# First attention: the whole mask on TensorE, 64x32 tiles, a head per column group

**Trace summary.** The page is one execution under the profiler, slowest core; times in us unless marked ns, Lnnn a source line. Parts: engine busy times, 40 slices in busy tenths (PEclk is TensorE's granted clock), DMA queues, the critical chain, the costliest instruction groups (busy, mean ns, idle before and its releaser), DMA issues. The chain is left out here.

```text
span 1088.6 us, 28902 instructions; the slowest of 8 cores (1080.2 to 1088.6 us)
## 1 busy us (share of the span) xinstructions
PE 989.8 (91%) x10927; PEld 471.1 (43%) x10927; DVE 884.0 (81%) x3183; ACT 765.5 (70%) x1079; POOL 222.4 (20%) x197
## 2 busy tenths in 40 slices
PE   5978999999999999999999999996574689999967
PEld 3753333333333333333333333335443355656646
DVE  6648888999999999999999999955686777775316
ACT  3554888999999999999999999992342154444432
POOL 1102011211000000000000000000343287888820
PEclk8876888999999999999999999999567599999979
DMA  8793112111111111111111111100800311302010
GB/s 233 222 297 108 21 36 45 44 40 46 26 22 28 24 24 26 23 28 24 23 28 22 26 24 23 17 1 2 290 27 1 75 32 46 72 21 52 2 53 6
DMA packets 81928, 58.85 MB, mean 54 GB/s; under 512 B 45892, under 2 KB 73366, under 8 KB 81405
## 3 DMA queue, kind: packets, MB, share of 16 engines
q1 hardware_dynamic: 79197, 49.13, 18.7%
q10 hardware_dynamic: 2592, 7.87, 1.9%
HBM read 40.77 MB, written 8.57 MB: 45 GB/s over the span
## 5 line engine op out<-in xcount | busy, mean ns | idle before, releaser
L732 ACT ACTIVATE a_probs<-psS 128x1024 f32<-128x1024 f32 (+2 forms) x512 | 429.5, 862 | 45.3 <-PE psS L648 41.8
L782 DVE CUSTOM_DVE_ANT_0 a_junk<-psT,a_mask 128x384 f16<-128x384 f32 (+1 forms) x683 | 373.2, 572 | 14.8 <-PE psT L620 14.7
L663 PE MATMUL psX<-a_probs,a_values 128*9 128x256 f32 x3072 | 242.1, 388 | 1.1 <-ACT a_probs L732 1.1
L648 PE MATMUL psS<-a_queries,a_keys 64*128 64x256 f16 x1664 | 220.7, 277 | 1.2 <-ACT psS L741 0.6
L620 PE MATMUL psT<-a_keys,a_queries 64*128 64x384 f16 (+1 forms) x683 | 207.5, 347 | 0.7 <-DVE a_top L782 0.5
L782 DVE CUSTOM_DVE_ANT_0 a_junk<-psX,a_mask 128x384 f16<-128x384 f32 (+1 forms) x341 | 194.7, 571 | 7.3 <-PE psX L620 7.3
L633 PE MATMUL psS<-a_mask_t,a_stack 128*64 128x512 f16 (+1 forms) x1024 | 149.2, 372 | 0.2 <-ACT a_probs L732 0.2
L741 ACT COPY psS<-a_filling 128x1024 f32<-128x1024 f32 x128 | 130.3, 1018 | 4.6 <-POOL a_filling L820 0.5
L620 PE MATMUL psX<-a_keys,a_queries 64*128 64x384 f16 (+1 forms) x341 | 118.2, 347 | 0.2
L620 PEld LDWEIGHTS psT<-a_keys,a_queries 64*128 64x128 f16 x683 | 60.0, 94 | 97.7 <-issue 51.0
L799 DVE COPY psS<-a_filling 128x512 f32<-128x512 f32 x128 | 88.8, 694 | 15.8 <-ACT a_probs L732 14.3
(11 more groups left out here) (395 smaller groups left out, 1361.4 us busy)
## 6 DMA issues: line engine op xcount, KB each, us to landing
p_ctxT<-in_ctx_t SPq DMA_DIRECT2D x6, 832.0 KB, 13.7
a_keys<-a_kd SPq DMA_DIRECT2D x96, 48.0 KB
a_both<-a_made_first SPq DMA_DIRECT2D x32, 132.0 KB, 2.5
a_kd<-p_kst ACTq DMA_DIRECT2D x10, 416.0 KB, 8.7
a_queries<-a_lowest SPq DMA_DIRECT2D x256, 0.5 KB, 2.1
a_both<-a_made_last SPq DMA_DIRECT2D x32, 100.1 KB, 2.3
a_kd<-p_raw ACTq DMA_DIRECT2D x6, 416.0 KB, 9.6
a_keys<-a_kd SPq DMA_DIRECT2D x96, 24.0 KB
```

The lines of the kernel that those rows point to most:

```text
L648: ins = nc.tensor.matmul(m.psS[:, o:o + T], keys[r, 4 * buf + hh, key_cols(cs[x])], queries[r, buf, hh, :], start=False, stop=True, skip_g ...
L663: ins = nc.tensor.matmul(psO[o:o + VW, :], w.values[:, b, PROB_ORDER[at], h, :], probs[:, n % 2, at, :], start=(sl == 2), stop=False, skip ...
L732: nc.scalar.activation(dst, slot_chunks0(sl), ACT.Exp).then_inc(exp_done, 1)
L782: nc.vector.tensor_tensor_reduce(junk[:, (8 * n + i) % 3, 0:PIECE[j]], psA[(8 * n + i) % 3][:, 0:PIECE[j]], mask[:, t, PIECE_AT[j]:PIECE_A ...
```

**Timings so far.**

| what | value |
|---|---|
| time, median of 3 runs | 1077.48 us (1077.14 to 1078.01) |
| span of the profiled execution, slowest core | 1088.6 us |
| TensorE (PE) busy | 989.8 us, 91% |
| VectorE (DVE) busy | 884.0 us, 81% |
| ScalarE (ACT) busy | 765.5 us, 70% |
| GpSimd (POOL) busy | 222.4 us, 20% |
| TensorE matmuls | 10927 |
| granted TensorE clock, 200 to 700 us | 1.00 |
| TensorE clock granted over the span, by core | 0.908 to 0.915 |

**Reference program.**

```python
q = (query @ Wq.T + bq).reshape(B, T, H, D).transpose(0, 2, 1, 3)
k = (key @ Wk.T + bk).reshape(B, S, H, D).transpose(0, 2, 1, 3)
v = (value @ Wv.T + bv).reshape(B, S, H, D).transpose(0, 2, 1, 3)
scores = jnp.einsum('bhtd,bhsd->bhts', q, k) * scale
scores = scores + attn_mask[None, None, :, :]
probs = jax.nn.softmax(scores, axis=-1)
out = jnp.einsum('bhts,bhsd->bhtd', probs, v)
```

**Patch.** TensorE lays the mask of all 13 chunks, the copies of ScalarE and VectorE go. First pass, mask and scores are cut into 64x32 tiles (64 rows, one of four groups of 32 columns), so that one matmul of before is four. In the weighing each of the four column groups works for a head of its own, with staggered starts; a head's sum is complete in one group, and the `gather` matrix goes. ScalarE copies the outputs of four heads at once; those of all batches but the last go to memory and are read back for the end of the attention. The mask in SBUF doubles in size and is prepared in four rounds instead of two. The loop runs two iterations longer.

```diff
-MASK_ROUNDS = 2
+MASK_ROUNDS = 4
-SLOT_BANKS = [([0, 4], [1, 5]), ([2, 6], [3, 7]), ([8, 12], [9]), ([10], [11])]
+SLOT_BANKS = [([0, 2], [1, 3]), ([4, 6], [5]), ([8, 10], [7]), ([12], [9, 11])]
+SLOT_KEPT = [3, 4, 5, 5]
+COLUMNS = 4
+CW = P // COLUMNS
+FIRST_ROUND = [0, 3, 6, 10]
+RESIDENT = (B - 1) * H // 4
+def first_round(n):
+    return SC * (n // 4) + FIRST_ROUND[n % 4]
...
-                    nc.tensor.matmul(psA[p % 3][:, 0:PIECE[j]], tokens, keys[r, 4 * buf + hh, o:o + PIECE[j]],
-                                     start=True, stop=True).then_inc(a_full, 1)
+                    for k in range(COLUMNS):
+                        cols = slice(CW * k, CW * (k + 1))
+                        ins = nc.tensor.matmul(psA[p % 3][cols, 0:PIECE[j]], tokens[:, cols],
+                                               keys[r, 4 * buf + hh, o:o + PIECE[j]], start=True, stop=True)
+                    ins.then_inc(a_full, 1)
...
                 def cover(n, sl):
+                    if 4 * n + sl >= 2:
+                        pe.wait_ge(exp_done, 4 * n + sl - 1)
+                    for k in range(COLUMNS):
+                        cols = slice(CW * k, CW * (k + 1))
+                        for bank, cs in enumerate(SLOT_BANKS[sl]):
+                            r, o = slice(64 * bank, 64 * bank + 64), slot_at(sl, bank)
+                            at = COLUMNS * BANK_CHUNKS[bank].index(cs[0]) + k
+                            nc.tensor.matmul(m.psS[cols, o:o + len(cs) * T], w.stack32[r, :],
+                                             w.mask_t[r, at:at + COLUMNS * (len(cs) - 1) + 1:COLUMNS, :],
+                                             start=True, stop=False, skip_group_check=True)
...
                 def score(n, sl):
-                    if sl in filled:
-                        pe.wait_ge(filled[sl], n + 1)
                     for x in range(2):
+                        for k in range(COLUMNS):
+                            cols = slice(CW * k, CW * (k + 1))
+                            for bank, cs in enumerate(SLOT_BANKS[sl]):
+                                if x < len(cs):
+                                    r, o = slice(64 * bank, 64 * bank + 64), slot_at(sl, bank) + x * T
+                                    ins = nc.tensor.matmul(m.psS[cols, o:o + T],
+                                                           keys[r, 4 * buf + hh, key_cols(cs[x])][:, cols],
+                                                           queries[r, buf, hh, :], start=False, stop=True,
+                                                           skip_group_check=True)
                     ins.then_inc(b_full, 1)
...
+                def weigh(it, rounds):
+                    first = first_round(it - 1)
+                    total = first_round(it) - first
+                    if 0 in rounds:
...
+                        if it - 1 < HEADS:
+                            pe.wait_ge(exp_done, 4 * (it - 1) + 1)
+                    for r in rounds:
+                        if r >= total:
+                            continue
                         for j in range(4):
+                            done, at = divmod(first + r - FIRST_ROUND[j], SC)
+                            n = 4 * done + j
+                            if 0 <= n < HEADS:
+                                ins = nc.tensor.matmul(outputs(done)[CW * j:CW * j + VW, :],
+                                                       w.values[:, n // H, PROB_ORDER[at], n % H, :], kept(n, at),
+                                                       start=(at == 0), stop=(at == SC - 1), skip_group_check=True)
+                        ins.then_inc(pv_done, 1)
...
-                    nc.scalar.copy(slot_chunks0(1), w.filling[:, 0:len(SLOT_ORDER[1]), :]).then_inc(filled[1], 1)
...
-                    nc.vector.tensor_copy(slot_chunks0(3), w.filling[:, len(SLOT_ORDER[1]):, :]).then_inc(filled[3], 1)
```

More of the change, by code:

```diff
@@ L145 @@
 GROUPS0 = B * H // 4
[L146 removed]
+MASK_ROUNDS = 4
 FAR = 60000.0
 CONTEXT_PIECES = -(-SC // 2)
[L150 removed]
+SLOT_BANKS = [([0, 2], [1, 3]), ([4, 6], [5]), ([8, 10], [7]), ([12], [9, 11])]
+SLOT_FIRST = [0, 0, 0, T]
 SLOT_ORDER = [[c for bank in banks for c in bank] for banks in SLOT_BANKS]
 SLOT_START = [sum(len(x) for x in SLOT_ORDER[:i]) for i in range(4)]
+SLOT_KEPT = [3, 4, 5, 5]
 PROB_ORDER = [c for slot in SLOT_ORDER for c in slot]
[L155 to L158, removed]
+BANK_CHUNKS = [[c for banks in SLOT_BANKS for c in banks[i]] for i in range(2)]
+COLUMNS = 4
+CW = P // COLUMNS
+MASKED = COLUMNS * len(BANK_CHUNKS[0])
+FIRST_ROUND = [0, 3, 6, 10]
+RESIDENT = (B - 1) * H // 4
+def first_round(n):
+    return SC * (n // 4) + FIRST_ROUND[n % 4]
 def key_cols(c):
@@ L193, in block_attention0 @@
         w.banks = [m.psT[0], m.psT[1], m.psT[2], m.psO]
+        w.stored = nc.dram_tensor("a0_stored", (RESIDENT, P, T), F32, kind="Internal").ap()
+        w.group_stored = [s.sem(f"a0_group_stored{i}") for i in range(2)]
+        w.early_loaded = s.sem("a0_early_loaded")
         prepare0(nc, m, s, dram, w)
-        w.folded = sb("a0_folded", [P, GROUPS0, T])
+        w.resident = sb("a0_resident", [P, NG0, T])
         attend0(nc, m, s, dram, w)
@@ L237, in prepare0 @@
     rows_stored, const_loaded = s.sem("p0_rows_stored"), s.sem("p0_const_loaded")
-    mask_loaded = s.sem("p0_mask_loaded")
-    w.filling_loaded, w.attn_clamped, w.pack_loaded = x_loaded[0], attn_clamped, first_loaded
+    mask_loaded = [s.sem(f"p0_mask_loaded{i}") for i in range(2)]
+    w.pack_loaded = first_loaded
+    w.late_loaded = [(ctx_ready[0], 48), (ctx_ready[1], 48), (ctx_ready[2], 32), (x_loaded[0], 16), (x_loaded[1], 16)]
     mask_step, cleared, q_done = (s.sem(f"p0_{n}") for n in ("mask_step", "cleared", "q_done"))
     ZEROED = 2
-    per_round = HALVES0 // MASK_ROUNDS
-    rounds = [range(r, r + per_round) for r in range(0, HALVES0, per_round)]
+    per_round = MASKED // MASK_ROUNDS
     with ExitStack() as stack:
@@ L270, in load_mask @@
                 def load_mask(r):
-                    for half in range(2):
-                        sp.dma_start(raw[64 * half:64 * half + 64, r, :, :],
-                                     dram["mask_t"][:, rounds[r][0]:rounds[r][-1] + 1, :]).then_inc(mask_loaded, 16)
+                    if r >= 2:
+                        sp.wait_ge(mask_step, ZEROED + 3 * (r - 1))
+                    for bank in range(2):
+                        for half in range(2):
+                            p0 = 64 * bank + CW * half
+                            sp.dma_start(raw[p0:p0 + CW, r % 2, :, :],
+                                         dram["mask_t"][bank, :, r * per_round:(r + 1) * per_round, :]
+                                         ).then_inc(mask_loaded[r % 2], 16)
                 load(0)
@@ L485, in _ @@
                     if nb in (1, 2):
-                        mask(nb - 1)
+                        mask(2 * nb - 2)
+                        mask(2 * nb - 1)
                     if nb == 2:
@@ L533, in attend0 @@
         mask = w.attn_mask
-        probs = sb("a0_probs", [P, 2, SC, T])
-        turned = m.xn[:, 0:8, :].rearrange("p (n a) d -> p n (a d)", a=2)
+        probs = [sb(f"a0_probs{sl}", [P, SLOT_KEPT[sl], len(SLOT_ORDER[sl]), T]) for sl in range(4)]
+        early = m.xn[:, 0:16, :].rearrange("p (g a) d -> p g (a d)", a=2)
+        stage = sb("a0_stage", [P, 2, T])
         junk, top = sb("a0_junk", [P, 3, PIECE[0]], F16), sb("a0_top", [P, 2, TT, 4])
@@ L544, in place, with slot_at, outputs, kept @@
             return n // 4 % KEPT0, n % 4
+        def slot_at(sl, bank):
+            return (2 * (sl % 2) + bank) * BANK + (SLOT_FIRST[sl] if bank == 0 else 0)
         def slot_chunks0(sl):
[L547 to L550, removed]
+            o = slot_at(sl, 0)
+            return m.psS[:, o:o + len(SLOT_ORDER[sl]) * T].rearrange("p (c t) -> p c t", t=T)
+        def outputs(gr):
+            return m.psO[:, gr % 2 * T:(gr % 2 + 1) * T]
+        def kept(n, at):
+            sl = max(i for i in range(4) if SLOT_START[i] <= at)
+            return probs[sl][:, n % SLOT_KEPT[sl], at - SLOT_START[sl], :]
         AHEAD0 = 2
-        ITERATIONS = range(-AHEAD0 - 1, HEADS + 2)
+        ITERATIONS = range(-AHEAD0 - 1, HEADS + 4)
         with nc.Block() as block:
@@ L583, in load_context, with store_group, load_early @@
                                      .to_broadcast([P, n])).then_inc(piece_loaded, 16)
+                def store_group(gr):
+                    sp.wait_ge(out_taken, gr + 1)
+                    sp.dma_start(w.stored[gr], stage[:, gr % 2, :]).then_inc(w.group_stored[gr % 2], 16)
+                def load_early(b):
+                    for i in range(2):
+                        sp.wait_ge(w.group_stored[i], 16 * (b + 1) * NG0 // 2)
+                    sp.dma_start(early[:, NG0 * b:NG0 * (b + 1), :],
+                                 w.stored[NG0 * b:NG0 * (b + 1)].rearrange("g p t -> p g t")).then_inc(w.early_loaded, 16)
```

(121 more changed lines are left out.)

97 lines of the change are left out of this document (19 added, 78 removed).

**After the run.** Run time went down by 1.7%.

The changed kernel takes 1059.37 us (median of 4 runs, 1058.58 to 1061.07) against 1077.74 us (1077.14 to 1078.24) for the kernel before: a ratio of 0.983, 95% interval 0.9814 to 0.9845. That is 18.4 us less, about half of the 38 us forecast.

A forecast was written before the change was run, and what follows sets the result against it. VectorE bounds the first attention before, TensorE after at some 4.4 us a head: minus 58 us, against mask preparation up to 14, weighing 5 and outputs a few us, about minus 38 us. Predicted 1040 us, range 1000 to 1130.

The forecast's parts named there:

- 38 us forecast: Whole kernel: minus 58 us in the heads, less the costs outside them, sums to about minus 38 us.
- The bound of before: First attention: VectorE, busy 194.97 of 200 us, loses its 0.69 us mask copy, leaving about 4.05 us a head.
- forecast 3.4: ScalarE in the first attention: loses its 1.02 us fill and three of four 0.37 us output copies, leaving about 3.4 us.
- TensorE's new price: TensorE per head: mask 4 x 0.22, scores as much, pieces about 1.0, weighing about 1.65: some 4.4 us, becoming the bound.
- The rival: TensorE: tiles not side by side at full rate, or 25 ns per instruction: 5.5 us a head, about 1175 us; slower 0.28.
- The costs outside the heads: Added time: mask preparation up to 14 us, four more weighing iterations 5 us, outputs back from memory a few us.
- 0.45 us a head below before: minus 58 us: First attention, 128 heads: TensorE as the new bound makes each head 0.45 us shorter, minus 58 us in all.
- the first term: The gain over the first attention's heads with TensorE as bound: minus 58 us.
- the second: The costs set against the gain: mask preparation up to 14 us, weighing iterations 5 us, returning outputs a few us.

**Why the prediction was half right.**

**Main cause of the outcome.** Where nothing pauses and the clock is full, a head takes 4.40 us instead of 4.87, nearly as forecast, which is worth about 60 us over the loop of 127 heads. But on the slowest cores 26 to 29 us of that went to pauses: SyncE's queue of DMA issues is nearly full at the shorter head, and TensorE waits for row maxima that SyncE issues too late. On one chip the changed kernel took 1058.6 us; with 55 of SyncE's issues (output stores and context loads) handed to ScalarE, all bytes the same, it took 1045.4 us, and with the key and query loads of most heads left out altogether 1042.8 us. In that last run no core waited for a DMA, and every core ran from its first to its last row maxima in 564 to 566 us, against 566 to 584 us for the changed kernel there.

**The bound of before** was said to be VectorE, 97.5% busy, relieved by 0.69 us a head when its copy of the mask goes. Right: after, it is at 88 to 91% on core 3 and waits for TensorE. It has 4.15 us of work a head (forecast 4.05), ScalarE 3.3 (forecast 3.4, where its own terms, 4.55 less 1.02 and three quarters of 0.37, give 3.25).

**TensorE's new price** was summed to 4.4 us a head, if eight 64x32 tiles run side by side. Right in the mechanism and in the sum: 512 columns of mask take 0.22 us in each of the eight tiles, and where nothing pauses and the clock is full a head takes 4.40 us. The rival, that the tiles would not run side by side or that each of the 220 matmuls costs 25 ns, did not come: the number of matmuls had no price of its own. (The number itself was wrong: the trace has 142 matmul records a head, not 220, since each of the 13 chunks is weighed by one matmul with two records, 26 a head; the prediction had counted 104.)

That the sum is exact is in part luck. The 0.22 us for 512 columns was read from four matmuls of before in 0.44 us, all taken as 512 columns wide; two of them are 256, and 0.10 us of the 0.44 is a change of tile shape. Mask and scores were counted as four full slots, 0.88 us each, while a head's 13 chunks fill the eight tiles for about 0.72 us (an estimate: 20 matmuls of 512 and 12 of 256 columns a head in eight tiles). Against these 0.3 us too much stands a price that the sum has only inside its weighing rounds, that of changing the tile shape. With the tiles of the first-pass pieces alone undone, eight changes more a head, the kernel took 1185 us and a head 5.50 us. So the uniform shape is a condition of the gain, and the prediction took the tiles only as the way to lay a larger mask.

**The costs outside the heads** were put at 20 us or so. By parts on core 3: the first row maxima come at 99.6 instead of 88.4 us, 11 us later (10 in the mean of the eight cores), for the four rounds of mask preparation and its loads (forecast up to 14; the passes on VectorE are 1.09, 1.09 and 2.08 us, so two more rounds are 8.5 us). From the last row maxima to the end it is 372.4 instead of 367.1 us, 5 us for the longer tail and the outputs read back (forecast 5 and a few). Together 16 us, close.

**The step that failed** is that TensorE, once VectorE was relieved, was taken as the only bound, so that "0.45 us a head below before: minus 58 us" went into the sum whole. A head without pauses is that much shorter, but the sum has no term for SyncE, which has to issue the row maxima of each head in time. It was put at nothing without a look at that queue. Timed from the first to the last row maxima, where 127 heads at 4.40 us would take 559 us, after took 566.4 us on core 0, but 584.7 us on core 3 and 587.7 us on core 1, and the kernel's time is that of the slowest core. The profile of before had the warning: SyncE had 118 us of slack in 500, 24%, and a head 9% shorter with one DMA in 26 more takes half of it. The second bound that was looked for was only among the compute engines.

**By the sum:** at 4.87 us a head before would run the loop in 618 us without the stretch at a clock of 0.81 that its profiled execution had (an estimate), and 559 us is about 60 us less. Plus 16 us outside the heads and 26 to 29 us of pauses gives minus 15 to minus 18 us; measured were 18.4 us. The prediction's minus 38 is this sum without the pauses, with the first term 2 us too small and the second some 4 us too large. The pauses themselves come out of the trace: from 110 to 660 us TensorE waits 21.7 us for DMAs and 1.0 us for other causes on core 1, 14.9 and 4.0 us on core 3, and the lowered clock behind the pauses costs about 7 us on either (an estimate from the granted clock in windows of 30 us, 0.89, 0.94 and 0.94 on core 1). That is 30 and 26 us.

**What the gain is depends on the chip.** On a second chip the same change was worth 30 us, not 18: before took 1089 us there, 11 us more than on the first, and after 1058.6 us, as on the first. By the profiles it goes with a stretch from about 100 to 192 us in which the granted clock is 0.81. In before VectorE is only 87% busy there, and the loop takes 629 us in place of the 618. The slowest cores of the changed kernel lose nothing by it: in one execution an odd core with the stretch took 582.4 us for the loop and one without it 584.3 us, with 10.2 and 19.4 us of waits for DMAs. What brings that stretch stays open.

Open are also why query loads are issued in 0.43 us on odd cores and 0.30 us on even ones, and what the one or two waits of 1.4 to 3.0 us on five of the eight cores are that the profile puts down to "issue", present only since the change, whose instruction stream has grown from 1.43 to 2.70 MB.

**What to carry to other kernels.**

A queue that only issues DMAs is an engine with a busy share like any other: count its issues per round, times the median that the profile shows for one (0.3 to 0.6 us here), and compare with the shortened round before crediting a gain. When it is near full, reordering hands the delay from one transfer to the next (with the row maxima issued first, TensorE waited for keys instead), while moving issues to an engine with room, at the same bytes, removes most of it. On TensorE, keep neighbouring matmuls in one tile shape: many small tiles of one shape beat somewhat fewer, larger ones with a change between, and the loss shows as the distance from one group's start to the next one's. When a row groups matmuls, check the width of each in the code before taking a rate from it.

**What the runs showed of the hardware.**

- Eight 64x32 tiles in f16 streamed side by side: 512 columns in 0.22 us in each. Two 128x64 tiles of before took 0.24 us for the same width.
- A change of tile shape cost about 0.10 us beyond the streaming, between 128x32 and 64x32, 64x32 and 64x128, and 128x64 and 64x128 alike. The kernel with a sixth fewer matmul records in the attention but eight such changes more a head took 1185 us against 1059 us.
- An issue on SyncE took 0.26 to 0.59 us in the ordinary case but up to 2.3 us at times. The same query load was issued in 0.30 us on the even cores and 0.43 us on the odd ones, in before and in after.
- A pause of 2 us on TensorE was followed by a granted clock of 0.80 over the next window of 5 us.
- From about 110 to 190 us the granted clock was 0.81 on all eight cores of before, on six cores of the changed kernel in one execution and on none in another. VectorE, the bound of before, was 87% busy there and 97.5% behind it.
